# Taking out the products of zeros that TensorE runs ahead of its waits

### What does this kernel compute?

```python
xn = _layernorm(x, axis=-1)
x = x + gnn0(xn, src, dst) + mix0(xn)           # 3 graph attention layers; 4 linear-attention blocks with feed-forward
x = x + moe0(_layernorm(x))                     # 8 experts, 2 per token, hidden width 1024
xn = _layernorm(x, axis=-1)
x = x + gnn1(xn, src, dst) + mix1(xn)           # graph attention with 8 heads; linear attention with a small MLP
x = x + moe1(_layernorm(x))                     # 16 experts, 2 per token, hidden width 512
```

### Which lines change?

All calls of `keep_warm`, its definition and the `warm` argument of `turn_norm` are removed: 176 products with their weight loads. Nothing else is changed; the short products of zeros that clear a bank in `count_block` stay.

```diff
-            def keep_warm(n, b=5):
-
-                for _ in range(n):
-                    pe.matmul(mps[:, b * 512:(b + 1) * 512], zero_b[:, 0:P], zero_b[:], start=True, stop=True)
-
-            def turn_norm(src, warm=0, whole=False, bank_free=None):
+            def turn_norm(src, whole=False, bank_free=None):
...
-                keep_warm(warm)
...
-                turn_norm(normed, warm=12 if i == 0 else 0)
+                turn_norm(normed)
...
-                turn_norm(normed, warm=0 if i < GAT else 11)
+                turn_norm(normed)
...
             def moe(m, experts, width):
-                turn_norm(normed, warm=6 if m == 0 else 30,
-                          bank_free=(lambda: pe.wait_ge(S["x_updated"], 2 * DEPTH)) if m == 0 else None)
-                keep_warm(3, 0)
+                turn_norm(normed, bank_free=(lambda: pe.wait_ge(S["x_updated"], 2 * DEPTH)) if m == 0 else None)
...
                 ins.then_inc(S["gate_filled"], 1)
 
-                keep_warm(10, 0)
                 pe.wait_ge(S["chosen_ready"], m + 1)
...
                 ins.then_inc(S["combT_filled"], 1)
-                keep_warm(14, 0)
...
                 ins.then_inc(S["moe_bias_filled"], 1)
-                keep_warm(6)
...
-            turn_norm(xn_tok, warm=20)
-            keep_warm(3, 0)
+            turn_norm(xn_tok)
...
-            turn_norm(normed, warm=20, whole=True)
-            keep_warm(8, 0)
+            turn_norm(normed, whole=True)
```

### What did one profiled run look like?

One profiled execution on the slowest core, in us unless ns is written; L12 is line 12 of the kernel. 1 busy time (PEld: TensorE's weight loads), 2 busy tenths in 40 slices (PEclk: granted clock), 3 DMA queues, 4 the chain that ended last, 5 costly groups with the idle time before them and its releaser, 6 DMA issues. The chain is left out here.

```text
span 872.5 us, 13315 instructions
## 1 busy us (share of the span) xinstructions
PE 735.5 (84%) x3885; PEld 534.5 (61%) x3886; DVE 480.6 (55%) x1302; ACT 271.3 (31%) x564; POOL 142.2 (16%) x180
## 2 busy tenths in 40 slices
PE   4777888899799979998999989959788747899991
PEld 3333336587658766875677989945654523468890
DVE  4788896065426452645045222236986997763336
ACT  1556562432343243422211222201105553012220
POOL 4100002020301020112316100035010100260005
PEclk9999999999999999999999999987889967899995
DMA  9910001000200021002022464433000200029613
GB/s 346 368 49 0 0 0 49 1 1 1 106 40 1 1 85 60 1 1 113 32 97 84 156 238 172 154 128 114 1 0 1 96 1 1 0 70 362 223 36 89
DMA packets 29426, 71.47 MB, mean 82 GB/s; under 512 B 2745, under 2 KB 20802, under 8 KB 25410
## 3 DMA queue, kind: packets, MB, share of 16 engines
q1 hardware_dynamic: 27458, 65.62, 20.7%
q0 software_dynamic: 1920, 5.25, 1.9%
HBM read 56.32 MB, written 14.53 MB: 81 GB/s over the span
## 5 line engine op out<-in xcount | busy, mean ns | idle before, releaser
L1555 PEld LDWEIGHTS mps<-q_T,ff_w 128*128 128x128 f32 x736 | 88.3, 195 | 7.9 <-issue 6.5
L1555 PE MATMUL mps<-q_T,ff_w 128*128 128x128 f32 x736 | 89.4, 279 | 4.3 <-DMA ff_w<-in_moe_w 2.6
L1873 PE MATMUL gps<-ff_w,att_T 128*128 128x256 f32 x368 | 85.5, 381 | 2.1 <-ACT att_T L782 1.7
L1555 PE MATMUL mps<-normed_T,ff_w 128*128 128x512 f32 (+1 forms) x288 | 82.3, 441 | 2.7 <-DVE normed_T L921 2.7
L463 POOL TENSOR_SCALAR var_eps<-mv 128x2 f32<-128x2 f32 (+1 forms) x36 | 10.0, 277 | 447.3 <-DVE mv L895 401.6
L1555 PE MATMUL mps<-ff_w,arena 128*128 128x256 f32 x360 | 79.0, 380 | 4.3 <-ACT arena L615 4.3
L1635 PE MATMUL gps<-graph 128*128 128x512 bf16 x352 | 65.7, 317 | 13.2 <-DVE graph L991 6.9
L1555 PEld LDWEIGHTS mps<-ff_w,arena 128*128 128x128 f32 x360 | 68.0, 190 | 14.4 <-ACT arena L615 5.4
L1873 PEld LDWEIGHTS gps<-ff_w,att_T 128*128 128x128 f32 x368 | 67.4, 190 | 11.6 <-ACT att_T L782 2.4
L1555 PEld LDWEIGHTS mps<-normed_T,ff_w 128*128 128x128 f32 x288 | 44.8, 193 | 39.9 <-issue 36.3
L1282 DVE TENSOR_SCALAR att_T<-mps,moe_b 128x128 f32<-128x128 f32 x92 | 29.7, 348 | 61.5 <-PE mps L1555 61.5
(11 more groups left out here) (359 smaller groups left out, 1218.2 us busy)
## 6 DMA issues: line engine op xcount, KB each, us to landing
ff_w<-in_moe_w SPq DMA_DIRECT2D x16, 1024.0 KB, 6.9
ff_w<-in_moe_w SPq DMA_DIRECT2D x24, 512.0 KB, 5.4
ff_w<-in_ff_w SPq DMA_DIRECT2D x8, 1024.0 KB, 11.2
mix_w<-in_mix_w SPq DMA_DIRECT2D x4, 1024.0 KB, 4.8
expert_out<-arena SPq DMA_DIRECT2D x32, 128.0 KB, 1.9
expert_in<-arena SPq DMA_DIRECT2D x1, 3456.0 KB, 25.4
expert_out<-arena SPq DMA_DIRECT2D x1, 3456.0 KB, 30.5
graph<-expert_in SPq DMA_DIRECT2D x1, 1792.0 KB, 11.5
```

Source lines behind the costliest of these rows:

```text
L1555: ins = pe.matmul(out[:, c:c + w], lhsT, rhs[:, c:c + w], start=(n == 0), stop=(n == len(pairs) - 1))
L1873: ins = pe.matmul(gps[:, 512:512 + D], hid_chunk[:, j, :], wd[:, j, :], start=(j == 0), stop=(j == J - 1))
```

### How fast was the old version?

| | before |
|---|---|
| time, median of 3 (lowest to highest) | 872.54 us (869.76 to 874.73) |
| profiled execution: its own time, its span | 874.47 us, 872.5 us |
| TensorE busy, share of the span | 735.5 us, 84% |
| VectorE busy | 480.6 us, 55% |
| mean granted TensorE clock | 0.939 |
| products of zeros at line 1567 | 176, 47.5 us busy |
| idle just before those products | 10.8 us |

### What did the forecast say?

The prediction took most stages to be bounded by TensorE, with short waits for VectorE, ScalarE or a transfer. Its terms summed to +7.4 us, less about 1.4 us swallowed by the weight wait, giving 878.5 us, range 871 to 885 us.

### Did it help?

New time over old: 1.0095, so slower.

| | before | after |
|---|---|---|
| time, median (lowest to highest) | 872.84 us (869.76 to 874.73), 4 runs | 882.20 us (881.17 to 883.25), 4 runs |
| ratio after to before, 95% interval | | 1.0095 (1.0071 to 1.0119) |
| span of the profiled execution | 872.5 us | 881.3 us |
| TensorE busy | 735.5 us | 713.2 us |
| mean granted TensorE clock | 0.939 | 0.902 |

Without the products the kernel is 0.95% slower. TensorE loses only 22.3 us of busy time although 47.5 us of products of zeros are gone: the products that are left run longer. A correction to the description above: the products were issued by eleven calls, which come to sixteen groups in one execution.

A forecast was written before the change was run, and what follows sets the result against it.

The forecast's parts named there:

- That a wait of over 2 us costs about 1.7 us of half clock where TensorE bounds: Twenty products behind idle stretches: 6.27 us after 2.04 us idle, 4.55 us after 0.66 us; a clock drop costs about 1.7 us.
- the other side of the forecast: Clock stays up through most gaps of about 2.5 us; kernel ends at about 868 us; faster by over 0.5%: chance 0.08.
- The second attention at +0.9 us, the rest under VectorE: Second attention: removing its products of zeros costs +0.9 us, with the rest hidden under VectorE.
- The routing of the second mixture at +2.4 us: Second mixture of experts: its routing costs +2.4 us again, as in the first mixture.
- Less 0.5 us at the gate of the second mixture: Second mixture: about 0.5 us won, since three removed products stood on the path for 1.28 us, with low clock behind them.
- The routing of the first mixture at +2.4 us, of which its wait for weights swallows 1.4 us: First mixture: routing products of 2.54 us take about 2.4 us more at half clock; the 2.56 us weight wait returns about 1.4 us.
- The fourth block at +1.7 us: Fourth layer: 2.54 us of zeros become idle and the clock falls before expansion products that bound the stage, +1.7 us.
- The start at +0.5 us: Start of the kernel: the products are mostly hidden behind the wait for the graph counts, so removal costs +0.5 us.
- Nothing between the mixtures: Between the two mixtures: about nothing, since the tiles can be turned as they come.

### Why was the prediction right in size, and wrong in where?

The forecast was 878.5 us (range 871 to 885 us), slower; measured were 882.2 us against 872.84 us, ratio 1.0095 (1.0071 to 1.0119). The main cause of the slower time is TensorE's clock at the places where its next products are waited for, and above all in the second attention. There 28 products of zeros filled two waits. Without them TensorE idles 4.25 and 2.37 us, its granted clock over the first expansion of the feed-forward falls from 1.00 to 0.59, and the stretch up to the next wait takes 19.06 instead of 15.45 us: 3.6 of the 8.8 us between the two traces. With these 28 put back alone the ratio to the kernel before was 1.0056 (1.0034 to 1.0077), 0.39 points less; with them alone taken out of the kernel before it was 1.0031 (1.0010 to 1.0052). With 64 columns each instead of 512 they helped nothing measurable (1.0091, 1.0060 to 1.0121), and the clock over the expansion was 0.68: it is the time for which they keep the engine busy that counts. The rest of the 9.4 us lies in smaller places, read from traces: the expansion of the fourth block, the gate of the second mixture, the first mixture, and the place between the mixtures. The times of the runs don't show these apart. Another 1.5 us of the 8.8 stand between the turning of the scores and the turn of the second attention, where the seven other traces, with the same code there, have none of it: chance of the clock, as far as is known.

The sum of the prediction was +7.4 us less 1.4 us, so +6.0 us, where 9.4 us were measured. That it came so near is in part luck: the second attention was put 2.7 us too low and the place between the mixtures up to 2 us too low, the gate of the second mixture had the wrong sign, and against these the second mixture's routing, put at +2.4 us, cost nothing. The steps one by one:

- **That a wait of over 2 us costs about 1.7 us of half clock where TensorE bounds, and that the products prevent it.** The mechanism holds, the price doesn't hold as a fixed one. Behind the two waits of the second attention it was 3.0 us on the first expansion alone (from 3.5 to 6.6 us for its wide products). Behind a single wait of 2.0 to 2.8 us it was about 1.7 us in some executions and nothing in others of the same code, as is shown below for the other side of the forecast.
- **The second attention at +0.9 us, the rest under VectorE.** This is the step that failed most: the stretch grew by 3.6 us, and by 3.3 to 3.6 us in each of the four other traces that lack the wide products. VectorE bounds the long stretch behind (busy for 42.96 of 43 us from 690 to 733 us of the trace before, TensorE for 23.29), but it waits for a row product that stands behind the first expansion in TensorE's order (1.08 us before, 4.10 us after), and so the delay was passed on whole.
- **The routing of the second mixture at +2.4 us.** Wrong: 8.58 us from its first product to the experts against 8.54 us before. The products did run at half clock (4.23 us for twenty against 2.53 us), yet the second group became shorter and a wait of 0.7 us in front of the experts closed. The gain of the products at this place is none.
- **Less 0.5 us at the gate of the second mixture.** Wrong in sign. The 1.28 us of zeros on the path are gone, but the gate products then took 4.46 instead of 2.17 us; from the last turn of a head to the routing 1.46 us were lost in the pair of traces. All four traces without the products there took 26.89 to 26.90 us; of the four with them two took 24.26 us and two 25.44 to 25.46 us, so the loss is 1.4 to 2.6 us.
- **The routing of the first mixture at +2.4 us, of which its wait for weights swallows 1.4 us.** The routing stretch grew by 1.55 us (from 5.44 to 6.99 us; 6.0 to 6.2 us in three other traces without the products). From the gate to the experts it was 16.5 us in each of the four traces with the products in the mixtures and 17.9 to 19.4 us in the four without: in two of these the gate's twenty products ran at half clock too (4.4 us instead of 2.3 us), which the prediction had not counted. What is given back comes not from the wait for weights, which stayed (2.58 against 2.56 us). In the pair of traces short waits in the first experts closed, and the experts as a whole took 106.22 us instead of 107.66 us. Beyond the pair it holds only in part, the one trace with a wait for weights of 5.12 us left out: among traces in which the clock fell behind the wait for weights the experts took 107.66 us with the products and 106.22 and 107.50 us without, and among those in which it stayed up 105.91 and 106.16 us with and 105.44 and 105.59 us without. So 0.2 to 1.4 us of 1.4 to 2.9 us came back. The weights are asked for when a buffer comes free, so that wait moves along with the delay.
- **The fourth block at +1.7 us.** In the pair of traces +1.1 us (64 expansion products in 18.66 us instead of 17.56 us). From the output projection of the block to its second feed-forward half it took 27.66 to 27.67 us in the four traces with the eleven products and 28.72 to 29.16 us in the four without.
- **The start at +0.5 us.** The twelve products there don't hide in a wait; they delay the first turn by 3.9 us and the projection by 3.0 us. Taken out alone they changed the time by a ratio of 1.0011 (0.9984 to 1.0038): what is won is not kept up to the end.
- **Nothing between the mixtures.** +0.3 us in the pair of traces, as forecast; but 1.0 to 2.0 us in three other traces without the products there (32.3 to 33.4 us against 31.4 us). So a term put at nothing cost up to 2 us.

The other side of the forecast was that the clock stays up through most gaps of about 2.5 us. It does through some of them. A group of 32 products stands behind the wait for an expert's weights in every version of the kernel, with no product of zeros just ahead of it. Behind waits of 2.34 to 2.83 us it took 3.81 us, at a clock of 1.00, in four traces, and 5.42 to 5.44 us in three, the kernel before and the kernel after among them (in the eighth the wait was 5.12 us and the group took 6.34 us). The kernel before and the one that lacks only the 28 products of the second attention are the same code up to there, and took 5.44 and 3.81 us. The twenty products behind the gap of 2.04 us at the end of the first block took 6.21 to 6.27 us in four traces and 4.58 us in four. One of the traces at full clock, with the 28 products put back alone:

```profile
130.70 4.58 PE L1555 MATMUL mps<-att_T,q_T 128*128 128x256 f32 x20 [2.04 <-DVE att_T L1140]
...
507.47 3.81 PE L1555 MATMUL mps<-q_T,ff_w 128*128 128x128 f32 x32 [2.83 <-DMA ff_w<-in_moe_w]
```

So the 6.27 us from which the prediction took its price are one outcome of two. The page "TensorE: Matmul & The Clock Gate" of the Trainium skill (section "Why this matters for your kernels") advises against idle gaps of over about 3 us between bursts of products. In this case shorter gaps were followed by half clock too, the one of 2.04 us in four traces of eight; the measurement decides.

### What carries over to other kernels?

Products of zeros ahead of a wait can pay where the next real products are waited for by another engine from their first to their last, or bound the stage themselves; where a half-clock product still ends before something else that the next step needs, they gave nothing. Look in the trace for the granted clock over the first products behind each wait, and ask of each such group what its consumer waits for. And check that the zeros end before the wait does: twelve at the start of this kernel held ready work back by 3.9 us. Don't price a wait by one trace: the same wait cost 1.7 us in one execution and nothing in the next.

### What did the runs show of the hardware?

**The clock falls differently in runs of the same instructions.** Up to the output of the first block the kernel after and three of the experiments are the same code. They came there at 134.43, 130.70, 131.55 and 130.39 us. The first projection, twenty products behind the same turn, in the kernel after and then with the 28 products of the second attention put back:

```profile
14.40 6.73 PE L1555 MATMUL mps<-mix_w,normed_T 128*128 128x256 f32 x20 [0.57 <-DVE normed_T L921]
```

```profile
14.40 4.58 PE L1555 MATMUL mps<-mix_w,normed_T 128*128 128x256 f32 x20 [0.57 <-DVE normed_T L921]
```

Start and idle time ahead are equal to 0.01 us, and the length differs by 2.15 us. So the chip's change of clock is not tied to the kernel's own course alone. The times of one version differed by up to 12 us between executions (with the first twelve products out), and the clock went with them: the quickest, 867.53 us, had a mean granted clock of 0.950, the slowest, 879.78 us, one of 0.931. The Trainium skill says in "TensorE: Matmul & The Clock Gate", section "What's actually happening", that the chip's watch on activity runs on its own, whatever moment the kernel starts at, so the point of change varies from run to run; the two lines above agree. What follows for reading: in such a kernel a difference of 2 us in one stretch of one trace is not yet a finding; the stretch of the second attention is one because its values fall into two narrow groups, 15.45 to 15.46 us in three traces with the wide products and 18.71 to 19.08 us in five without.

**Busy time, not instructions.** In the second attention twenty products of 64 columns ended in 0.76 us, and the clock over the expansion behind was 0.68; twenty of 512 columns filled 4.49 us, and it was 1.00.
